# Cross-attention in two offset groups of eight heads, with shift rows moved into the stacks by a transfer

### What is the reference?

```python
def _L0_xattn_ref(query, key, value, mask, ...):
    q = (query @ wq.T + bq).reshape(B, Tq, 16, 16).transpose(0, 2, 1, 3)      # k, v alike
    scores = jnp.clip(jnp.einsum('bhqd,bhkd->bhqk', q, k) * scale, -100.0, 100.0)
    attn = jax.nn.softmax(jnp.where(mask == 0, -jnp.inf, scores), axis=-1)
    return jnp.einsum('bhqk,bhkd->bhqd', attn, v)...@ wo.T + bo
def _L0_ffn_ref(x, ...):
    def step(c, xt):                                  # scan over the 32 images
        ft = jax.nn.sigmoid(xt @ wf.T + c @ uf.T + bf)
        it = jax.nn.sigmoid(xt @ wi.T + c @ ui.T + bi)
        gt = jnp.tanh(xt @ wc.T + c @ uc.T + bc)
        return ft * c + it * gt, None
    c_final, _ = lax.scan(step, c0, x)
    return jnp.tanh(jnp.einsum('tbi,oi->tbo', x, wo) + c_final @ uo.T + bo)
def _L1_xattn_ref(query, key_in, value, group_prob, mask, ...):
    logits = jnp.einsum('bhqd,bhkd->bhqk', q, k) / jnp.sqrt(dh) + ((1.0 - mask) * -1e9)[:, None]
    attn = jax.nn.softmax(logits, axis=-1) * group_prob[:, None]
    return jnp.einsum('bhqk,bhkd->bhqd', attn, v)...@ wo_k + wo_b
x = x + jnp.tanh(g_xattn[0]) * _L0_xattn_ref(_layernorm(x), ctx, ctx, mask, ...)
x = x + jnp.tanh(g_ffn[0]) * _L0_ffn_ref(_layernorm(x), ...)
x = x + jnp.tanh(g_xattn[1]) * _L1_xattn_ref(_layernorm(x), ctx, ctx, group_prob, mask, ...)
x = x + jnp.tanh(g_ffn[1]) * _L1_ffn_ref(_layernorm(x), ...)   # self-attention and experts
```

### What was edited?

The sixteen heads of a cross-attention are handled as two groups of eight. The maxima of the first four units cover group 0 and those of the last four group 1, so each group's shift is made, turned and moved on its own. The shift goes as high and low rows into rows 96 to 99 of the query stack, by a DMA that ScalarE issues; the keys' stack has ones and zeros there, and the selector products are gone. Units 0 to 3 of the second pass run at the end of an image's step, units 4 to 7 in the first half of the next. In layer 0 one VectorE instruction clips the scores and applies the mask, and writes to SBUF, where the exponential reads; the mask's product is gone there. The six halves of the cell's gates stand at other places of the step. The parts lie in DRAM so that a stack is loaded by 8 DMAs in place of 12, with rows of 8 KB for the queries. The key mask, the group probability and the turned shift have two buffers.

```diff
             def store_parts(L, n, part, hl, ready, dst, N):
                 sp.wait_ge(ready.sem, ready.at(L, n))
-                sp.dma_start(dst[n, part].rearrange("(m p) t -> p m t", p=P),
+                sp.dma_start(dst[n, part].rearrange("r (m j t) -> j r m t", m=KT, t=N),
                              hl[:, part, :, 0:N].bitcast(F32)).then_inc(parts_stored.sem, 16)
 
             def load_stacks(L, slot, n):
 
                 sp.wait_ge(parts_stored.sem, parts_stored.at(L, n))
                 sp.wait_ge(scores_made.sem, scores_made.at(L, n - 2))
-                for stack, src, order in ((q_stack, q_d[L], (0, 0, 1)), (k_stack, k_d[L], (0, 1, 0))):
-                    for par in range(2):
-                        for i, part in enumerate(order):
-                            rows = slice((3 * par + i) * HD, (3 * par + i + 1) * HD)
-                            dst = stack[rows, slot] if stack is q_stack else stack[rows, slot, :, par, 0:KN[L]]
-                            sp.dma_start(dst.bitcast(F32),
-                                         src[n, part].rearrange("(j a d) t -> a d j t", a=2, d=HD)[par])\
-                              .then_inc(stack_loaded.sem, 16)
+                queries = q_stack[:, slot].rearrange("p j t -> p (j t)").bitcast(F32)
+                sp.dma_start(queries[0:2 * BOTH], q_d[L][n].rearrange("l r n -> (l r) n")).then_inc(stack_loaded.sem, 16)
...
+            def keys_mask(L, slot, n):
+
+                pool.wait_ge(mask_loaded.sem, mask_loaded.at(L, n))
+                pool.sem_inc(passed, 1)
+                if L == 0:
+                    pool.wait_ge(clipped.sem, clipped.at(0, n - 2))
+                else:
+                    pool.wait_ge(scores_made.sem, scores_made.at(1, n - 2))
+                pool.sem_inc(passed, 1)
+                pool.tensor_scalar(mask_k[0:S2, slot, :], mask_ti[0:S2, :], MASKED, -MASKED, ALU.mult, ALU.add)\
+                    .then_inc(mask_k_ready.sem, 1)
...
             def exponential(L, m, u):
+                at = probs[0:KQ[L], u % NPR, :]
+                if L == 0:
+                    act.wait_ge(clipped.sem, clipped.at(0, m, u + 1))
+                    act.activation(at, at, ACT.Exp, scale=SCALE).then_inc(probs_ready.sem, 1)
+                    return
                 act.wait_ge(scores_made.sem, scores_made.at(L, m, u + 1))
                 if u >= NPR:
 
...
+            def move_half(L, slot, m, g):
+                half = PAIRS // 2
+                act.wait_ge(shift_t_ready.sem, shift_t_ready.at(L, m, g + 1))
+                act.dma_start(q_stack[STACK:SHIFTED, slot, half * g:half * (g + 1)].bitcast(F32),
+                              shift_t[0:H, g, :].bitcast(F32)).then_inc(shift_moved.sem, 16)
...
+            def shift_half(L, m, g):
+
...
+                dve.wait_ge(tops_read.sem, tops_read.at(L, m, 4 * (g + 1)))
+                if L == 0:
+                    link(dve.tensor_scalar(top2[:, :, half], top[:, :, half], -1.0, FLOOR, ALU.mult, ALU.min))
+                    dve.wait_ge(dve_chain, chain.at())
+                    link(dve.tensor_scalar(top2[:, :, half], top2[:, :, half], -CLIP, None, ALU.max))
...
+                dve.wait_ge(shift_t_made.sem, shift_t_made.at(L, m - 1, g + 1))
                 dve.wait_ge(dve_chain, chain.at())
-                dve.tensor_tensor(low, heads, high.bitcast(F32), ALU.subtract).then_inc(shift_ready.sem, 1)
-
-            def clip(m, u):
-                dve.wait_ge(raw_made.sem, raw_made.at(0, m, u + 1))
-                dve.tensor_scalar(score[0:S2, u % 2, :], score[0:S2, u % 2, :], CLIP, -CLIP,
-                                  ALU.min, ALU.max).then_inc(clipped.sem, 1)
-
...
+                link(dve.tensor_copy(parts[:, :, :, 0], heads))
+                dve.wait_ge(dve_chain, chain.at())
+                dve.tensor_tensor(parts[:, :, :, 1], heads, parts[:, :, :, 0].bitcast(F32), ALU.subtract)\
+                    .then_inc(shift_ready.sem, 1)
...
+            def clip(slot, m, u):
+                dve.wait_ge(scores_made.sem, scores_made.at(0, m, u + 1))
+                if u == 0:
+                    dve.wait_ge(mask_k_ready.sem, mask_k_ready.at(0, m))
+                if u >= NPR:
+                    dve.wait_ge(pv_made.sem, pv_made.at(0, m, u - NPR + 1))
+                else:
+                    dve.wait_ge(pv_made.sem, pv_made.at(0, m - 1, u + NPR + 1))
+                dve.scalar_tensor_tensor(probs[0:S2, u % NPR, :].rearrange("p (a q) -> p a q", a=2),
+                                         score[0:S2, u % 2, :].rearrange("p (a q) -> p a q", a=2), FLOOR - CLIP,
+                                         mask_k[0:S2, slot, :].unsqueeze(1).to_broadcast([S2, 2, S]),
+                                         ALU.max, ALU.min).then_inc(clipped.sem, 1)
...
             def cross_body(L, slot, m, n, l, r, p):
-                for u in range(8):
+                bounded = clip if L == 0 else group
+                for u in range(4):
                     if m is not None:
                         maximum(L, m, u)
                     if u == 1 and r is not None:
-                        dve.wait_ge(rstd1_ready.sem, rstd1_ready.at(0, r))
-                        dve.wait_ge(xt1_made.sem, xt1_made.at(0, r - 1))
-                        normal(xn1, y, mv1, rstd1).then_inc(xn1_ready.sem, 1)
-                    if L == 0 and u == 3 and l is not None:
-                        attended(0, l)
+                        cell_rows(r)
+                if m is not None:
+                    shift_half(L, m, 0)
+                if n is not None:
+                    queries_low(L, n)
+                if r is not None:
+                    cell_rows_low(r)
+                for u in range(4, 8):
+                    if l is not None:
+                        bounded(1 - slot, l, u)
                     if u == 5 and n is not None:
-                        queries_low(L, n)
-                if m is not None:
-                    shift(L, m)
-                if n is not None:
-                    keys_low(L, n)
...
-                if L == 1 and l is not None:
-                    attended(1, l)
-                if L == 1 and n is not None:
-                    values(1, 1 - slot, n)
-                for u in range(8):
+                        keys_low(L, n)
+                for u in range(4, 8):
                     if m is not None:
-                        if L == 0:
-                            clip(m, u)
-                        else:
-                            group(m, u)
-                    if u == 1 and L == 0 and n is not None:
-                        values(0, 1 - slot, n)
-                    if u == 4 - L and p is not None:
-                        stats_of(L, p)
-                    if u == 6 + L and l is not None:
-                        add_bias(L, l)
-                    if u == 7 and p is not None:
-                        normalised(L, p)
-                if l is not None:
+                        maximum(L, m, u)
+                    if u == 5 and n is not None:
+                        values(L, 1 - slot, n)
+                    if u in (6, 7) and l is not None:
+                        attended(L, l, tiles=(u - 6,))
+                if m is not None:
+                    shift_half(L, m, 1)
+                    bounded(slot, m, 0)
+                    bounded(slot, m, 1)
+                if p is not None:
+                    stats_of(L, p)
+                if m is not None:
+                    bounded(slot, m, 2)
+                    bounded(slot, m, 3)
+                if l is not None:
+                    add_bias(L, l)
                     add_rows(L, l)
+                if p is not None:
+                    normalised(L, p)
...
+            def shift_half(L, m, n, l, g):
+                pe.wait_ge(shift_ready.sem, shift_ready.at(L, m, g + 1))
+                if g == 1:
+                    pe.wait_ge(shift_t_ready.sem, shift_t_ready.at(L, m, 1))
...
+                if g == 0 and n is not None:
+                    pe.wait_ge(ql_ready.sem, ql_ready.at(L, n))
...
+                for t in range(QT):
+                    ins = pe.transpose(work[0:H, 1, t * P:(t + 1) * P],
+                                       shift_hl[:, t, H * g:H * (g + 1)].bitcast(F32), ident[:])
+                ins.then_inc(shift_t_made.sem, 1)
...
 
                 kq = KQ[L]
                 j, kt = unit(L, u)
-                depth = SHIFTED if L == 2 else STACK
                 for par in range(2):
                     ins = mm(score[0:kq, u % 2, par * S:(par + 1) * S],
-                             k_stack[0:depth, slot, j, par, kt * P:kt * P + kq], q_stack[0:depth, slot, j, :],
-                             start=par == 0, stop=L == 2)
+                             k_stack[0:SHIFTED, slot, par, j * KN[L] + kt * P:j * KN[L] + kt * P + kq], q_stack[0:SHIFTED, slot, j, :],
+                             start=par == 0, stop=L != 1)
                 return ins
 
```

(185 more changed lines are left out.)

290 lines of the change are left out of this document (157 added, 133 removed).

### What did one profiled run look like?

How to read it: one execution, slowest core, us unless ns; L and a number is a source line. 1 busy time by engine, 2 the same in 40 slices (tenths; PEclk the granted TensorE clock), 3 DMA queues, 4 the chain that set the end, 5 groups by cost and what they waited for, 6 DMA issues and landing times.

```text
span 3092.5 us, 63605 instructions
## 1 busy us (share of the span) xinstructions
PE 2754.9 (89%) x19784; PEld 2121.7 (69%) x19784; DVE 2018.3 (65%) x4484; ACT 1267.6 (41%) x2724; POOL 1038.5 (34%) x1176
## 2 busy tenths in 40 slices
PE   2899899899899866999999999499999999999998
PEld 2677787787777754776776776366766676666765
DVE  4666656656656635777777776466666666666665
ACT  1333333333333322343343343155555555555554
POOL 2233433433433334444444442122222222222221
PEclk8999999999999988999999999699999999999999
DMA  5554454554454406777778775455455545655562
GB/s 139 109 107 93 105 109 92 105 105 96 103 105 97 82 28 130 166 160 158 164 161 162 162 159 112 97 103 109 89 103 103 105 92 103 106 100 96 103 104 58
DMA packets 350829, 346.31 MB, mean 112 GB/s; under 512 B 119112, under 2 KB 328176, under 8 KB 350640
## 3 DMA queue, kind: packets, MB, share of 16 engines
q1 hardware_dynamic: 316528, 250.53, 44.7%
q0 software_dynamic: 30288, 92.08, 10.6%
q10 hardware_dynamic: 3952, 2.93, 0.4%
HBM read 219.56 MB, written 124.78 MB: 111 GB/s over the span
## 4 chain that ended last, share of the span: by engine, by line
PE 72%; DVE 13%; issue 8%; DMA 3%; ACT 2%; POOL 2%; SPq 1%; DVEq 0%; ACTq 0%; POOLq 0%
PE score L1122 25%; PE dense L1122 20%; PE work L1122 13%; PE o_ps L1122 10%; DVE top L856 6%; DVE qhl L831 2%; PE work L1134 2%; DMA k_stack<-k_d 1%; PE dense L1360 1%; SPq L421 1%; DVE score L883 1%; PE work L1252 1%; DVE xn L823 1%; ACT probs L652 1%; ACT att_n L718 1%
## 5 line engine op out<-in xcount | busy, mean ns | idle before, releaser
L652 ACT ACTIVATE probs<-score 120x512 f32<-120x512 f32 (+1 forms) x1024 | 601.6, 599 | 765.1 <-PE score L1122 756.3
L856 DVE TENSOR_REDUCE top<-score 128x4 f32<-128x480 f32 (+1 forms) x1024 | 660.7, 669 | 367.9 <-PE score L1122 359.4
L1122 PE MATMUL score<-k_stack,q_stack 96*128 96x240 f32 (+1 forms) x1536 | 485.3, 390 | 32.6 <-DVE top L856 20.7
L1122 PE MATMUL dense<-parts_w,turned_parts 128*128 128x512 f32 (+1 forms) x1920 | 490.6, 375 | 0.5 <-DVE att L905 0.5
L1122 PE MATMUL score<-q_stack,k_stack 96*120 96x256 f32 (+1 forms) x2048 | 442.8, 304 | 1.0 <-ACT shift_t L666 0.5
L1122 PEld LDWEIGHTS score<-q_stack,k_stack 96*120 96x120 f32 (+1 forms) x2048 | 318.6, 185 | 139.8 <-issue 78.6
L883 DVE TENSOR_SCALAR score<-score 120x512 f32<-120x512 f32 x256 | 175.5, 697 | 325.6 <-PE score L1122 325.5
L1122 PEld LDWEIGHTS score<-k_stack,q_stack 96*128 96x128 f32 x1536 | 298.0, 196 | 108.7 <-DVE top L856 63.7
L1122 PEld LDWEIGHTS dense<-parts_w,turned_parts 128*128 128x128 f32 x1920 | 325.2, 189 | 57.1 <-issue 13.0
L1122 PE MATMUL dense<-turned_parts,parts_w 128*128 128x256 f32 x2304 | 311.2, 285 | 7.5 <-POOL turned_parts L503 7.5
L1122 PE MATMUL score<-shift_t,sel 128*120 128x256 f32 x1024 | 300.2, 375 | 0.0
(11 more groups left out here) (168 smaller groups left out, 4396.8 us busy)
## 6 DMA issues: line engine op xcount, KB each, us to landing
q_stack<-q_d SPq DMA_DIRECT2D x576, 128.0 KB, 4.7
q_d<-qhl SPq DMA_DIRECT2D x192, 256.0 KB, 2.2
k_stack<-k_d SPq DMA_DIRECT2D x192, 128.0 KB, 7.6
k_stack<-k_d SPq DMA_DIRECT2D x384, 60.0 KB, 6.0
x_d<-y SPq DMA_DIRECT2D x64, 256.0 KB, 2.2
x_in<-x_d POOLq DMA_DIRECT2D x64, 256.0 KB, 4.9
x_res<-x_d POOLq DMA_DIRECT2D x64, 256.0 KB, 3.3
k_d<-khl SPq DMA_DIRECT2D x64, 256.0 KB, 2.1
```

Source lines behind the costliest of these rows:

```text
L652: act.activation(probs[0:KQ[L], u % NPR, :], score[0:KQ[L], u % 2, :], ACT.Exp, scale=SCALE)\
L856: dve.tensor_reduce(top[:, t, heads * j:heads * (j + 1)], score[:, u % 2, 0:heads * keys].rearrange("p (h k) -> p h k", h=heads), AX.X, AL ...
L1122: return pe.matmul(dst, lhs, rhs, start=start, stop=stop, skip_group_check=True)
```

### How long did it take before?

| what | value |
|---|---|
| median of 3 runs | 3095.12 us (3090.06 to 3097.81) |
| the profiled execution | 3094.41 us, span 3092.5 us |
| TensorE busy | 2754.9 us (89%), mean granted clock 0.978 |
| VectorE busy | 2018.3 us (65%) |
| ScalarE busy | 1267.6 us (41%) |
| GpSimd busy | 1038.5 us (34%) |
| chain that ended last | TensorE 72%, VectorE 13%, issue 8% |

### What was expected?

TensorE was taken to set the pace of layers 0 and 1 before the change, neither it nor VectorE having slack after. Over 32 steps, savings of 200 and 70 us give 3095 - 270 = 2825 us, range 2710 to 2950.

### Faster or slower?

Run time went up by 16.9%.

The changed kernel takes 3617.62 us (3614.87 to 3619.27, 4 runs) where the kernel before takes 3095.18 us: a ratio of 1.169 (95% interval 1.167 to 1.171), 522 us slower.

What follows compares the result with a forecast made beforehand.

Steps and rivals of the forecast that it cites:

- fewer, longer rows in the stack loads help only a transfer share: Layer 1's stack loads: the new rows help only a transfer share of 0.77, which ends off the path.
- Layer 2 keeps its work, so I leave it at its time.: Layer 2: its work is unchanged, so no change in its time was forecast.
- The removed products: Selector products in layers 0 and 1, plus layer 0's mask product: TensorE sheds 7.9 and 4.7 us per step.
- The new waits: TensorE and VectorE, without slack in fixed orders, wait for each other: some 1.5 us in layer 0's 27 us step.
- In layer 1 VectorE-bound: Layer 1's step was to take 20.8 us, set by VectorE, which keeps 17.6 us of work against TensorE's 17.0.
- The way to the other side: Layers 0 and 1: later reload, shift transfers and GpSimd roots, VectorE standing 9 us per step, about 3,150 us; slower: 0.08.

### Why was the prediction wrong?

The forecast was 2825 us, from 3095; the kernel took 3617.6 us. The main cause is one the forecast did not price at all: the new DRAM layout makes the store of the query and key parts a transfer whose outermost dimension is 4, and it runs on 4 of the 16 transfer engines (a busy share of 0.25 while it runs). Writing the same DRAM rows with 128 partitions outermost, and changing nothing else of the kernel's work, brought 3617.6 to 3172.5 us, so 445 of the 522 us lost are this store.

**The transfers were judged by the loads alone.** The step "fewer, longer rows in the stack loads help only a transfer share", which "ends off the path", looked at the side of the transfers that the change's words name, and put the transfers at nothing. The store beside it was in the diff as one line. In layer 1 the keys' store took 11.7 us to land in the changed kernel, where its landing took 1.9 us before, and it stands in a loop: keys' low part, store, load of the stacks, maxima of the next image. That loop then takes 33.6 us, more than the 23.0 us of the step before. The old layout put back into the changed kernel gave 3187.5 us, and the new layout alone in the old kernel took 3566.7 us, so neither the two groups nor the split second pass is needed for this loss.

Nor would the reload have stayed off the path with the old layout. With the selector products left out of the old kernel, layer 1's chain runs through the old store and its 12 loads, in a loop of 22.4 us per step against the forecast's 20.8.

**"Layer 2 keeps its work, so I leave it at its time."** It keeps its products, but its parts go through the same store: 1267.8 us in place of 1130.7, and 1128.8 us with the wide store. There the scores waited for the shift's small transfer on another queue, 4.6 us in place of 1.8 us.

**The removed products were mis-sized threefold.** The forecast took the groups' busy time, 7.9 us per step of layer 0 and 4.7 us of layer 1. Products overlap, and a group's busy time counts a product's latency although its neighbours run meanwhile: between 300 and 1000 us of the kernel before, the groups of products sum to 883 us, while TensorE was busy 643 us. With the selector products of both layers and layer 0's mask product left out of the old kernel, it took 2963.2 us: 130 us less, not 403. Layer 0 fell by 110 us (3.5 us per step), about as much as TensorE's busy time did (3.3 us). Layer 1 fell by 22 us (0.7 us per step) although TensorE's busy time fell by 1.6 us per step, because of the reload's loop.

**The new waits were under-sized.** The forecast allowed 1.5 us per step of new waits in layer 0, and gave no sum for the 20.8 us of layer 1. With the store mended, layer 0 took 1174.4 us, against the 1042.3 us that the old order reaches without the products: some 4.1 us per step over 32 steps, and in layer 1 by 868.3 against 787.2 us some 2.5 us. This takes the removal to be worth as much in either order, which no run shows. Where a good part of the waits lies is shown. At the end of a step VectorE does the output, the cell's statistics and the next image's rows in a row, and TensorE stands until the next maxima are read: moving the rows ahead of the output gave 64 us, and moving the statistics behind two maxima 58 us more, 61 us in layer 0, where the granted clock also rose from 0.96 to 1.00. In layer 1, giving each turned tile its own buffer and putting one unit's scores ahead of the turn back gave 29 us.

**"In layer 1 VectorE-bound" was wrong.** In the mended kernel with these moves and two in TensorE's order, but without the buffers, freeing VectorE of nearly the whole group multiplication, 3.5 us per step, left layer 1 at 820.7 us against 812.0. VectorE's load was not the limit. Round trips between TensorE and the engines that read its results were a part of it, the 29 us above; the rest is not taken apart.

**The way to the other side** was that units moved into the next step bring the stacks' reload late, VectorE stands for it, and the kernel takes 3,150 us. A late reload is what happened, but the narrow store made it late. With the wide store the kernel took 3172.5 us, near that number, but by luck: the loads of the keys' stack have 1% of its chain, and TensorE waits for VectorE and ScalarE. Only with the old layout put back does the reload stay in layer 1's chain, at 25.0 us per step.

**What was right:** TensorE does get rid of the products, and the changed order can win. With the wide store, some moves in the fixed orders and two buffers in layer 1, the same scheme took 2995.8 us, a ratio of 0.968 (0.967 to 0.970) to the kernel before. That is still above the 2963.2 us of the old order with the products left out, a version that leaves out the shift and layer 0's key mask altogether.

### What carries over to other kernels?

When a layout in DRAM is changed for the sake of its loads, read the store's access pattern too: count its outermost dimension, and follow the loop from the last value stored to the first use after the load. Price a removed product by what its piece takes in the chain of waits, or by a run without it, never by its group's busy time, and look which loop stands next in line: here the reload left 0.7 of 1.6 us per step. When two engines have fixed orders, what one does in a row at the end of a step is a wait for the other: here two moves there gave 122 us together, nearly the 130 us that leaving out the products gave in the old order.

### What did the runs show of the hardware?

A narrow store also holds up others. The issue of one key store, behind two query stores of 0.57 to 0.62 us on the same queue, took up to 4.86 us in the changed kernel, 0.37 us before. On another queue, layer 2's transfer of the shift took 4.6 us (median) beside the narrow stores, and 1.8 us both before and with the wide store.

TensorE's clock made the waits dearer. In layer 0 of the changed kernel, windows of one step (start and end in us, length, busy time of TensorE, its weight loads, VectorE, ScalarE and GpSimd, granted clock, busy share of the transfer engines, GB/s):

```profile
599.00:603.00 4.00, 1.68 (x15) 1.03 (x16) 3.65 (x10) 0.60 (x1) 3.65 (x4) 1.00 0.37 128
603.00:605.00 2.00, 2.00 (x11) 1.63 (x12) 2.00 (x5) 0.60 (x1) 1.21 (x3) 0.79 0.02 7
605.00:608.20 3.20, 3.20 (x11) 2.56 (x11) 1.65 (x6) 0.03 (x1) 0.41 (x1) 0.60 0.55 164
608.20:617.00 8.80, 7.98 (x68) 7.16 (x67) 4.55 (x9) 4.75 (x11) 0.39 (x1) 1.00 0.19 53
```

TensorE was busy 1.68 of 4.0 us; then, with the engine fully busy again, the clock fell towards its lower level of 1.2 GHz (0.60 of full speed as a mean of 3.2 us) and came back to 2.4 GHz. With the wide store and the next image's rows moved ahead, eight query products took 3.63 us at a granted clock of 0.50, after an idle time of 2.24 us. With the statistics and two pieces of TensorE's order moved as well they took 1.93 us at a granted clock of 1.00, after one of 1.42 us.
